# A Mamba-like layer on one core: the norm, the softplus sums and the loads of C placed at other steps of the scan

## What was changed

The five states at which GpSimd makes the product with C stay as they are. The statistics of all four token tiles of a batch are made before one power (`pow`) over four values per partition and one shift; before, each tile had its own. The second batch's norm moves from 8 steps to 24 steps ahead of the first step of the whole scan (times in the functions count from a batch's own first step). The input tiles of the norm use the buffers of softplus and of D*u instead of `side` and `yts`. The softplus matmul and its sum on GpSimd, D*u and u*delta move back by 1 to 2 steps; the sum of an output tile on GpSimd and its store move back by about ten steps; TensorE's accumulation of VectorE's products moves back by a quarter of a step; a row of C is asked for two steps ahead instead of four. Ring buffers: `sz` 6 to 5, `gf` 6 to 7.

```diff
-SZ = 6
-GF = 6
+SZ = 5
+GF = 7
...
 def norm_at(b, j):
-    return (-96 if b == 0 else -72 if b == 1 else -89.4) + .65 * j
+    return (-96 if b == 0 else -24 - PERIOD if b == 1 else 38.5 - 2 * PERIOD) + .5 * j
+NORM_LOAD = (-8.5, -8.5, -5.6, -5.9)
+NORM_STAT = (-5, -5.1, -3.9, -4)
+NORM_APPLY = (-1.4, -1.3, .1, .3)
...
 def x_at(b, i):
     if b == 0:
         return -88 + 8 * i
     if b == 1:
-        return (1.25, 7.75, 10, 17.25, 23.75, 26, 33.25, 39.5)[i] - PERIOD
-    return (-6 + (i + 1) // 2) * NS + (1.25 if i % 2 else 9.25 if i == 0 else 8)
+        return (.65, 8.9, 10.7, 16.65, 24.9, 26.7, 32.65, 40.47)[i] - PERIOD
+    return (-6 + (i + 1) // 2) * NS + (4.7 if i == 1 else .65 if i % 2 else 9.25 if i == 0 else 8.9)
...
-    return (i // PAIR - 1) * NS + 2.875 if i % 2 else (i // PAIR - 2) * NS + 9.625
+    return (i // PAIR - 1) * NS + 3.2 if i % 2 else (i // PAIR - 2) * NS + 9.9
...
-XP = -17
+XP = -14.2
 def dt_at(i):
-    return (i // PAIR - 1) * NS + (6.5, 7.25)[i % PAIR]
+    return (i // PAIR - 1) * NS + (7.7, 8.4)[i % PAIR]
 def out_at(j):
-    return PERIOD + j * NS + 4.25
+    return PERIOD + j * NS + 4.6
 def y_back_at(i):
-    return (i // PAIR + 1) * NS + (1.75, 2.6)[i % PAIR]
-BEGIN, END = -112, PERIOD
+    return (i // PAIR + 1) * NS + (2.2, 3)[i % PAIR]
+BEGIN, END = -112, PERIOD + NS
...
-        x_in = [side[1][:, :], side[0][:, :], yts[:, 0, :, :].rearrange("p a b -> p (a b)"),
-                yts[:, 1, :, :].rearrange("p a b -> p (a b)")]
+        x_in = [sp[0][:, :], sp[1][:, :], du[:, 0, :], du[:, 1, :]]
...
# TensorE
-                        if now == slot(x_at(b, i) + .4 * k):
+                        if now == slot(x_at(b, i) + .25 * k):
...
-                    if now == slot(t * NS + (1.25, 1.3)[p]):
+                    if now == slot(t * NS + (1.6, 1.65)[p]):
...
-                if part in (8, 10) and 0 <= step - 1 < STEPS and not pooled(step - 1):
-                    accumulate(step - 1, part // 2 - 4)
+                if part in (12, 14) and 0 <= step - 1 < STEPS and not pooled(step - 1):
+                    accumulate(step - 1, part // 2 - 6)
...
# ScalarE
-                    if now == slot(t * NS + (-7, -6.5)[p]):
+                    if now == slot(t * NS + (-5.6, -5.1)[p]):
...
+                        if t == 3 and b + 2 < BATCH:
+                            e.wait_ge(n_xturn.sem, n_xturn.upto(b + 2, TT))
...
# GpSimd
-                for j in range(TT):
-                    if now == slot(norm_at(b, j) - 1.5):
...
-                        e.tensor_tensor(rs[:, j % 2, 0:1], mv[:, j % 2, 1:2], power[:, :], ALU.pow).then_inc(n_rstd.sem, 1)
+                if now == slot(norm_at(b, 0) - 2):
...
+                    e.tensor_tensor(rs[:, :, 0:1], mv[:, :, 1:2], power[:, :, :], ALU.pow).then_inc(n_rstd.sem, 1)
...
-                    if now == slot(dt_at(i) + 1.9):
+                    if now == slot(dt_at(i) + (2.2, 2.6)[i % PAIR]):
...
-                    if now == slot(t * NS + (-5.3, -4.6)[p]):
+                    if now == slot(t * NS + (-3.8, -2.8)[p]):
...
-                    if now == slot(out_at(j) + 4.25):
+                    if now == slot(out_at(j) + 14.6):
...
# the DMA queue
-                    if now == slot(out_at(j) + 2.75):
+                    if now == slot(out_at(j) + 4.2):
...
-                    if now == slot(out_at(j) + 5.5):
+                    if now == slot(out_at(j) + 16):
...
-                if part == 12 and 0 <= step + 4 < STEPS:
-                    load_c(step + 4)
+                if part == 2 and 0 <= step + 2 < STEPS:
+                    load_c(step + 2)
```

More of the change, by code:

```diff
@@ L64, in taps_at @@
     if b == 1 and i in (1, 4, 7):
-        return x_at(b, i) + 2.25
-    return (x_at(b, i) // NS) * NS + (5.625 if x_at(b, i) % NS < 4 else 14.5)
+        return x_at(b, i) + 1.5
+    return (x_at(b, i) // NS) * NS + (5.6 if x_at(b, i) % NS < 4 else 6.4 if x_at(b, i) % NS < 6 else 14.6)
 def x_silu_at(b, i):
@@ L79, in z_at @@
     if b == 0 and i < 4:
-        return (-5, -3, 2.75, 3)[i]
-    return (i // PAIR - 1) * NS + 2.875 if i % 2 else (i // PAIR - 2) * NS + 9.625
+        return (-5, -3, 3, 3.5)[i]
+    return (i // PAIR - 1) * NS + 3.2 if i % 2 else (i // PAIR - 2) * NS + 9.9
 def z_silu_at(b, i):
@@ L91, in ffn_at @@
     if b == 0:
-        return (11.25, NS + 3.75, NS + 11.25, 2 * NS + 3.75)[j]
-    return (j - 2) * NS + 11.25
+        return (11.2, NS + 4.4, NS + 11.2, 2 * NS + 4.4)[j]
+    return (j - 2) * NS + 11.2
 def ffn_silu_at(b, j):
@@ L137, in dves, with sz_slot @@
     return k - pools(k)
+def sz_slot(p, i):
+    return 3 + p % 2 if i % 2 else p % 3
 def ffns(q):
@@ L204, in program @@
         sp = [sb(f"sp{i}", [P, TOK]) for i in range(2)]
[L205 to L208, removed]
+        stats = sb("stats", [P, TT, 6])
+        mv = sb("mv", [P, TT, 2])
+        rs = sb("rs", [P, TT, 2])
+        power = sb("power", [P, TT, 1])
         had = hp[:, 0, 0, 0:P]
-        x_in = [side[1][:, :], side[0][:, :], yts[:, 0, :, :].rearrange("p a b -> p (a b)"),
-                yts[:, 1, :, :].rearrange("p a b -> p (a b)")]
+        x_in = [sp[0][:, :], sp[1][:, :], du[:, 0, :], du[:, 1, :]]
         src = [ps(f"src{i}", [P, TOK]) for i in range(3)]
@@ L232, in program @@
         n_stat = count("n_stat", 3 * TT)
-        n_rstd = count("n_rstd", TT)
-        n_shift = count("n_shift", TT)
+        n_rstd = count("n_rstd", 1)
+        n_shift = count("n_shift", 1)
         n_norm = count("n_norm", TT)
@@ L280, in program @@
         p_act = sem("p_act")
-        p_dve = sem("p_dve")
+        p_ones = sem("p_ones")
         p_h = sem("p_h")
@@ L287, in program @@
         f_part.append(chd[:, 0:2, :, :].rearrange("p a b c -> p (a b) c"))
-        fold_b = [b_rep[0], b_rep[1], c_rep[0], c_rep[1], c_rep[2], c_rep[3], sp[0], sp[1]]
+        fold_b = [t[:, :] for t in b_rep[:2] + c_rep] + [t[:, :, :].rearrange("p a b -> p (a b)") for t in w_zt]
         def ring(b, i):
@@ L345, in norm @@
                         elif b == 1:
-                            e.wait_ge(n_xdbl.sem, n_xdbl.upto(0, 1))
+                            e.wait_ge(n_tap.sem, n_tap.upto(0, (TAPS - 1) * DT))
                         elif b > 1:
@@ L371, in front @@
                 for i in range(DT):
-                    if now == slot(XP + .2 * i):
+                    if now == slot(XP + .4 * (i // 2)):
                         if i == 0:
@@ L375, in front @@
                             e.wait_ge(n_tap.sem, n_tap.upto(b, (TAPS - 1) * DT))
+                            if b == 0:
+                                e.wait_ge(n_xnt.sem, n_xnt.upto(1, TT))
                         e.wait_ge(n_u.sem, n_u.upto(b, i + 1))
@@ L443, in back @@
                     for k in range(KT + 1):
-                        if now == slot(ffn_at(b, j) + .4 * k):
+                        if now == slot(ffn_at(b, j) + .35 * k):
                             if k == 0:
@@ L449, in back @@
                                     e.wait_ge(p_fscale, 1)
+                                    e.wait_ge(p_ones, 1)
                                     e.wait_ge(n_sz.sem, n_sz.upto(0, 4))
@@ L462, in back @@
                     for i in range(DT):
-                        if now == slot(out_at(j) + .4 * i):
+                        if now == slot(out_at(j) + .38 * i):
                             if i == 0:
@@ L512, in norm @@
                 for j in range(TT):
[L513 to L517, removed]
+                    if now == slot(norm_at(b, 0) + NORM_APPLY[j]):
+                        e.wait_ge(n_shift.sem, n_shift.upto(b, 1))
+                        e.activation(x_in[j], x_in[j], ACT.Identity, bias=rs[:, j, 1:2],
+                                     scale=rs[:, j, 0:1]).then_inc(n_norm.sem, 1)
+                    if now == slot(norm_at(b, j) + .4):
                         e.wait_ge(n_xturn.sem, n_xturn.upto(b, j + 1))
@@ L548, in front @@
                 for i in range(DT):
-                    if now == slot(x_at(b, i) + 1.9):
+                    if now == slot(x_at(b, i) + 1.3):
                         e.wait_ge(n_in.sem, n_in.upto(b, i + 1))
@@ L558, in front @@
                                      scale=cw[:, w:w + 1]).then_inc(n_tap0.sem, 1)
-                if now == slot(XP + 2):
+                if now == slot(XP + 1.6):
                     e.wait_ge(n_xproj.sem, n_xproj.upto(b, 1))
@@ L562, in front @@
                     if b == 0:
-                        e.wait_ge(p_fold, 3 * DT)
+                        e.wait_ge(n_xturn.sem, n_xturn.upto(1, TT))
                     e.copy(sp[1][0:NX, :], pb[NX:2 * NX, :]).then_inc(n_half.sem, 1)
@@ L575, in front @@
                             e.wait_ge(n_xdbl.sem, n_xdbl.upto(b, 1))
+                        elif i >= 6 and b + 2 < BATCH:
+                            e.wait_ge(n_xturn.sem, n_xturn.upto(b + 2, 2))
                         e.activation(t[:, :], pf[:, :], ACT.Abs, bias=ch[:, 1, i:i + 1],
@@ L591, in back @@
```

(70 more changed lines are left out.)

9 lines of the change are left out of this document (4 added, 5 removed).

## The program it belongs to

```python
# x: (16, 512, 512) f32, batch by batch
xn = layernorm(x)
xz = einsum('bld,ed->bel', xn, W_in); u, z = split(xz)      # 2 x 1024 channels
u = silu(causal_conv4(u) + conv_b)
dt_r, B, C = split(u^T @ W_x^T)                             # rank 32, 16 states, 16 states
delta = softplus(W_dt @ dt_r + dt_bias)
for t: state = state * exp(delta_t * A) + delta_t * u_t * B_t;  y_t = sum_n state * C_t
y = (y + D * u) * silu(z)
s = (y^T @ H) @ W_out^T                                     # H: Hadamard 1024 x 1024
g = silu(xn @ sum_r(factors_r) / sqrt(8) + bias)
out = x + s * g
```

## The kernel as it stood

| | |
|---|---|
| time, median of 3 runs | 4082.96 us (4078.68 to 4086.53) |
| the profiled execution's own time, span | 4090.27 us, 4088.5 us |
| TensorE (PE) busy | 3345.1 us, 82% |
| VectorE (DVE) busy | 3628.7 us, 89% |
| ScalarE (ACT) busy | 2462.3 us, 60% |
| GpSimd (POOL) busy | 3592.1 us, 88% |
| mean granted TensorE clock | 0.867 |
| DMA engines' share | 50.4% |

### One profiled run, no edit

How to read it: one execution, slowest core, us unless ns; L and a number is a source line. 1 busy time by engine, 2 the same in 40 slices (tenths; PEclk the granted TensorE clock), 3 DMA queues, 4 the chain that set the end, 5 groups by cost and what they waited for, 6 DMA issues and landing times.

```text
span 4088.5 us, 45450 instructions
## 1 busy us (share of the span) xinstructions
PE 3345.1 (82%) x13712; PEld 2012.9 (49%) x13712; DVE 3628.7 (89%) x4313; ACT 2462.3 (60%) x3680; POOL 3592.1 (88%) x1756
## 2 busy tenths in 40 slices
PE   6878888878878888788888888888787887887777
PEld 2444454454554545545445454545455455454444
DVE  5989989988989889899899899989998898999896
ACT  4666656656656566566565665666665665655653
POOL 5989899898898888888898988989989889889996
PEclk8888888888989889898888888889898898988888
DMA  5445454554555555545545455555555555555453
GB/s 190 157 160 162 164 170 155 173 168 155 178 163 160 168 161 170 166 156 171 166 162 173 159 162 171 167 164 158 171 165 162 164 166 174 155 169 162 153 167 113
DMA packets 362790, 669.53 MB, mean 164 GB/s; under 512 B 40721, under 2 KB 41105, under 8 KB 361266
## 3 DMA queue, kind: packets, MB, share of 16 engines
q1 hardware_dynamic: 362546, 666.63, 50.4%
HBM read 648.64 MB, written 17.83 MB: 163 GB/s over the span
## 4 chain that ended last, share of the span: by engine, by line
PE 38%; DVE 20%; POOL 19%; issue 15%; DMA 4%; ACT 2%; SPq 0%; DVEq 0%; POOLq 0%; ACTq 0%
PE yt L331 10%; DVE src L732 10%; POOL dbu L652 10%; PE pf L366 8%; PE px L473 7%; PE pb L425 6%; POOL hp L659 5%; POOL ug L683 4%; DVE chd L741 4%; DVE ug L771 2%; DMA b_rep<-bc_dram 2%; DVE hp L732 2%; PE pf L389 2%; PE yt L402 2%; DMA c_rep<-bc_dram 1%
## 5 line engine op out<-in xcount | busy, mean ns | idle before, releaser
L652 POOL TENSOR_TENSOR dbu<-ug,b_rep 128x1024 f32<-128x1024 f32 x1024 | 2407.8, 2363 | 360.3 <-DVE hp L732 215.3
L509 ACT ACTIVATE src<-delta,a_sb 128x512 f32<-128x512 f32 x2048 | 1374.3, 688 | 1232.1 <-DVE chd L741 1092.2
L732 DVE TENSOR_TENSOR_SCAN src<-src,dbu 128x512 f32<-128x512 f32 x1408 | 1648.5, 1213 | 277.1 <-POOL dbu L652 188.9
L331 PEld LDWEIGHTS yt<-ident,chd 128*128 128x128 f32 x5632 | 788.3, 164 | 622.1 <-issue 386.6
L331 PE MATMUL yt<-ident,chd 128*128 128x128 f32 x5632 | 943.9, 315 | 172.9 <-DVE chd L741 172.9
L741 DVE TENSOR_TENSOR chd<-src,c_rep 128x512 f32<-128x512 f32 x1408 | 907.2, 674 | 0.0
L659 POOL TENSOR_TENSOR hp<-hp,c_rep 128x1024 f32<-128x1024 f32 x320 | 755.8, 2362 | 0.0
L732 DVE TENSOR_TENSOR_SCAN hp<-src,dbu 128x512 f32<-128x512 f32 x640 | 745.0, 1204 | 1.7 <-ACT src L509 1.4
L366 PE MATMUL pf<-xnt,w_xt 128*128 128x512 f32 x984 | 542.7, 670 | 46.4 <-issue 28.5
L331 PE MATMUL yt<-ident,hp 128*128 128x128 f32 x2560 | 408.8, 312 | 209.3 <-POOL hp L659 209.0
L331 PEld LDWEIGHTS yt<-ident,hp 128*128 128x128 f32 x2560 | 344.4, 161 | 391.9 <-POOL hp L659 272.0
(11 more groups left out here) (82 smaller groups left out, 2390.2 us busy)
## 6 DMA issues: line engine op xcount, KB each, us to landing
b_rep<-bc_dram SPq DMA_DIRECT2D x1024, 256.0 KB, 3.8
c_rep<-bc_dram SPq DMA_DIRECT2D x1024, 256.0 KB, 3.9
w_xt<-in_w_in SPq DMA_DIRECT2D x128, 256.0 KB, 3.9
w_zt<-in_w_in SPq DMA_DIRECT2D x128, 256.0 KB, 4.8
side<-in_x SPq DMA_DIRECT2D x96, 256.0 KB, 4.6
out<-side SPq DMA_DIRECT2D x64, 256.0 KB, 3.9
yts<-in_x SPq DMA_DIRECT2D x32, 256.0 KB, 4.0
ug<-in_factors SPq DMA_DIRECT2D x4, 1024.0 KB, 10.1
```

What stands on the lines that cost most here:

```text
L331: mm = e.matmul(yt[i][:, j, :], data[:, m % 3, i, j * P:(j + 1) * P], ident[:, :], is_transpose=True, start=False, stop=k % NS == NS - 1 a ...
L509: e.activation(src[q % 3][:, :], delta[:, tile % 4, :], ACT.Exp, bias=0.0, scale=a).then_inc(n_decay, 1)
L652: e.tensor_tensor(dbu[:, k % 3, :, :], ug[:, s:s + PAIR, :], b_rep[k % 3][:, None, :].broadcast_to([P, PAIR, TOK]), ALU.mult).then_inc(n_d ...
L732: e.tensor_tensor_scan(to, src[q % 3][:, :], dbu[:, k % 3, i, :], 0.0, ALU.mult, ALU.add).then_inc(n_scan, 1)
```

## A guess before measuring

VectorE and GpSimd, handing each scan step to each other, were taken to hold the kernel. Terms of 57 + 10 + 20 + 8 - 25 = 70 us saved gave a forecast of 4013 us, range 3940 to 4100.

## On the chip

The edit cost 1.9% of the run time.

The changed kernel takes 4160.61 us (median of 4 runs, 4159.55 to 4162.4) against 4084.74 us (4078.68 to 4091.88): ratio 1.0186, 95% interval 1.0168 to 1.0203. It is 76 us slower where 70 us faster was forecast. The profiled span went from 4088.5 to 4158.2 us.

The account below looks back on a forecast made before the run.

Parts of the forecast that it names:

- The forecast gain: VectorE's scan waiting for GpSimd's product with B: spreading GpSimd's work between steps takes 30% off 188.9 us, 57 us.
- The step that failed is the last term: Set against the gains: later softplus and later accumulation make some new waits appear, put at 25 us.
- 20 of the 80.6 us: VectorE's product with silu(z) waiting for TensorE's transpose: the transpose comes sooner, saving 20 of 80.6 us.
- 10 of the 17.1 us: GpSimd's wait for loads of B: loads of C no longer hold the queue, saving 10 of 17.1 us.
- About 8: The norm: the power, moved statistics and an earlier second norm together give about 8 us at most.
- The way in which it would end slower: Softplus and u*delta too late for the next group's first step, or denser matmuls delaying accumulation: 4147 us; slower, chance 0.22.

## Looking back

### Why the prediction was wrong

**Main cause.** The kernel got slower because ScalarE's tap 0 of the convolution (its first product, read out of PSUM) was moved from 1.9 to 1.3 steps behind the TensorE matmuls that it reads, the x product (the projection of one channel tile), and the same change made that x product later and slower. The line stands in a part of the change that the diff above leaves out:

```diff
-                    if now == slot(x_at(b, i) + 1.9):
+                    if now == slot(x_at(b, i) + 1.3):
```

ScalarE works its queue in order and stood at this tap 0, with an exponential behind it for which VectorE's scan waited: 85.0 us of such waits before, 286.8 after. With the distance of tap 0 alone back at 1.9 steps for most tiles the wait fell to 99.0 us and the kernel took 3966.8 us, 194 less than the 4160.6 of the changed kernel and 118 less than before, although one such x product still took 6.16 us. The early tap 0 is not enough by itself: in the kernel before, the same 0.6 steps cost 57 us. Counted in steps of the group, tap 0 of the tiles whose x product stands in the second half of a group did not even move forward, since that product went from 8 to 8.9: tap 0 went from 9.9 to 10.2, and to 10.8 in the kernel of 3966.8 us. What counts is the room that it leaves behind the product. Which of the tiles' tap 0s bring the 194 us was not separated. The Trainium skill, "TensorE: Matmul & The Clock Gate", the table at its head, calls ScalarE's queue strict FIFO; the trace agrees, in that no exponential passes the waiting tap 0 (idle 3.28 us, the next exponential two instructions behind).

**The forecast gain was real.** I forecast 57 us from GpSimd's work being spread out, 30% of the 188.9 us that the scan waited for it. The wait went to 6.1 us, and it is not merely covered by the wait for ScalarE: with tap 0 later, where that one is 99.0, it is 8.2. Moving the two products u\*delta alone in the kernel before took 116 us off this wait and made the kernel 140 us faster (3947.8 us). The mechanism was right, the term was too small by more than half.

**The step that failed is the last term**, 25 us for "later softplus and later accumulation". It named the softplus, but as a small allowance, and did not look for what in ScalarE's queue would wait on TensorE. The shift of tap 0 appears nowhere in the prediction and so stands at nothing in its sum; nor did I read that ScalarE already waited 235.1 us for x products before. In place of 25 us of new waits the scan's wait for ScalarE alone grew by 202 us, and TensorE's for VectorE by 229. Three things then met, and each put back alone recovered more than the whole loss of 76 us: tap 0 (194 us), the softplus matmuls and sums in three groups of four (120 us), the transposes of y with VectorE's products behind them (108 us). They sum to 422 us, and the slowest and the fastest kernel here are 213 apart, so they are not to be added. They shorten the same wait, the scan's for ScalarE: 286.8 us in the changed kernel, 99.0, 166.2 and 199.4 with the one or the other put back. No run put back two of them together.

**How the softplus makes the x product late.** Both write the same PSUM bank, and the x product waits until ScalarE has read the second softplus tile; that wait was 0.38 us before and 1.75 us after, and in both kernels the product starts 0.1 us after that read ends. Then the x product itself took 6.50 instead of 3.67 us, at the granted clock of these rows (stretch, us, then busy time of PE, PEld, DVE, ACT, POOL, granted clock, DMA share, GB/s), before and after:

```profile
2120.51:2124.18 3.67, 3.67 (x10) 1.71 (x11) 3.67 (x5) 3.67 (x7) 3.43 (x3) 1.00 0.05 20
```

```profile
2184.54:2191.04 6.50, 6.50 (x10) 2.80 (x11) 4.53 (x5) 3.26 (x6) 6.00 (x4) 0.56 0.44 126
```

0.56 is a stretch almost wholly at 1.2 GHz, 1.00 one at 2.4. With the softplus back the same product took 3.67 us again. The kernel's mean granted clock did not fall (0.867 before, 0.872 after): in the first two groups of a batch the slow stretches moved from steps 13 to 2, the turn of the groups, to steps 3 to 5 and 9 to 11; at the latter ScalarE waits for the x product. The one at step 9 goes with TensorE's short waits at steps 8 and 9 (0.42 and 1.75 us): with the softplus back the second of them is 0.38 and the clock 1.00, and with the transposes of y back, where TensorE's wait at step 3 is halved and these stay, the product still takes 5.93 us. No run separates the clock from the later start.

**"20 of the 80.6 us" for the transpose of y.** I wrote that the transpose comes sooner; the diff puts it 0.4 to 0.45 steps later, and VectorE's product with silu(z) behind it another 0.15. VectorE's wait did go, to 3.2 us, but it turned round: TensorE's next transpose writes where VectorE's product still has to read, and TensorE now waits 250.3 us for it (21.6 before), at step 3 of the group 4.81 us in the first two groups of a batch and 6.68 in the third. I had the sign of VectorE's wait and missed TensorE's.

**"10 of the 17.1 us" for loads of B.** No such wait is left among the waits of the product with B. The DMA queue's own waits for GpSimd's product with C ahead of a load of C fell as I said, from 1817.2 to 648.8 us:

```profile
SPq L833 <- POOL hp L659: 1817.2, 319, 9.7
```

```profile
SPq L843 <- POOL hp L673: 648.8, 319, 3.8
```

What that was worth in time was not tried alone; the product with B waits longer for VectorE than before, which can cover a late load.

**"About 8" for the norm.** One power over four values takes 1018 ns (median), four powers over one took 550 each, so GpSimd saved 1.2 us a batch and not 1.6. The group with the norm became 1.4 us shorter; whether by this is not shown. But the earlier norm of the second batch stands on the only chain to the first scan: it began at 109.3 instead of 93.8 us, and with that norm back behind the x projection at 98.3, the kernel 12.6 us faster.

**The way in which it would end slower** was named, later softplus and denser matmuls, 1 us a group, 4147 us, at a chance of 0.22. That this lies near the measured 4160.6 is luck in part: the loss is not 1 us in each group, but 15.5 us at the start, 21.7 in the first batch and 43 in the batches of the middle, there on balance in the fourth group. The softplus half of it was right by another route than the one named: not through the first step of the next group but through PSUM and ScalarE's queue. The x projection moved to the fourth group, with tile 1's x product, cost 3.4 us in each batch (49 us of the kernel, by putting both back), which the prediction did not price.

**Left open:** the first batch, 250.6 to 272.3 us, kept 265 to 272 us in all variants of the changed kernel, and its cause was not tried. Nor were the later accumulation, the denser spacing of the matmuls, the later D\*u and the later sum and store of an output tile tried alone.

### What to carry to other kernels

When work is moved in in-order queues, list for each moved instruction what it will wait for and what stands behind it: a read out of PSUM put 0.6 steps too close behind its matmuls holds up an engine that looks 60% busy, and was worth 194 us here. A wait that goes from one engine (188.9 to 6.1 us) is a gain only if the next one in line is ready; read the group step by step, since equal sums (60.95 and 60.73 us) hid 3.6 us won at one step and 4.0 us lost at another. A retuning of some twenty offsets is best taken apart one number at a time: the best kernel here was the one before with one pair of offsets changed.

### What the runs showed of the hardware

GpSimd's power over 128x4 values took 1018 ns against 550 ns over 128x1, and the first one of the kernel 3021 ns against 2654. TensorE's mean granted clock does not tell which kernel is faster: it was 0.867 at 4084.7 us, 0.872 at 4160.6, and 0.881 at 4142.4 (the kernel before with tap 0 early). The same x product took 3.67 us at 1.00 and 6.50 us at 0.56, and a slow one cost little once ScalarE came for it later: with tap 0 at 1.9 steps it still took 6.16 us, in a kernel of 3966.8.
